# One block for the attention over heads and the feed-forward

### Which function is being tuned?

```python
x = x + xattn(layernorm(x), ctx_1024, ...)            # 2048 tokens of 512; 64 contexts of 257 keys, 16 heads
x = x + head_attention(layernorm(x), W_Q, W_K, W_V)
x = x + ffn(layernorm(x), w_gate, w_up, w_down)

def head_attention(x, W_Q, W_K, W_V):                 # within each token, over its 16 heads of 32
    Q, K, V = ((x @ W.T).reshape(B, L, H, hd) for W in (W_Q, W_K, W_V))
    tran_V = einsum('bldh,blhe->blde', softmax(swapaxes(K, -1, -2)), V)
    return einsum('blhd,blde->blhe', softmax(Q), tran_V).reshape(B, L, d)

def ffn(x, w_gate, w_up, w_down):                     # hidden 1536, int32 weights times 1/127
    h = silu(einsum('bsd,hd->bsh', x, wg)) * einsum('bsd,hd->bsh', x, wu)
    return einsum('bsh,dh->bsd', h, wd)
```

### What does the change do?

The block of the heads and that of the feed-forward become one. The feed-forward's tiles are placed by hand over memory that is free by then. The first six pieces of its weights are loaded at the heads' start, and the first eight (gate and up of the first chunk) are split during tiles 0 and 1: ScalarE scales each and then rounds it, and GpSimd computes the low part, which VectorE did before. The first 512 rows are read back from x2 at tile 10; VectorE computes their statistics and scales them in the steps of tiles 10 to 14. The last tile's step transposes them, one chunk at a time, with the split into high and low parts between its own operations. What is left of the last tile (normalising its softmax, transposing v, products, weighted sum) runs among the products of the feed-forward's chunks 0 and 1. Every SBUF tile is aligned to 64 bytes, and the scratch for dynamic DMA is set to 8192.

```diff
+        # (sync) during the heads
+            load(0, 0)
+            load(0, 1)
+            load_w(range(RING))                       # RING 6
+                if tile_of(t, i) == 0:
+                    load_w(range(RING, FIRST))            # FIRST 8
+                if tile_of(t, i) == 10:
+                    for done in x2_stored:
+                        sp.wait_ge(done.sem, done.at(1, 0))
+                    load_rows(m_xn, 0, m_x_loaded)
+                    load_w(range(FIRST, FIRST + RING))
...
+        # (gpsimd) step
+                if tile_of(t, i) in (0, 1):
+                    first_low(range(FIRST // 2 * i, FIRST // 2 * (i + 1)))
+                if tile_of(t, i) == 12:
+                    spread(0)
+            def first_low(numbers):
+                for n in numbers:
+                    pool.wait_ge(first_hi, n + 1)
+                    pool.tensor_tensor(pieces[n][2], raw[n % RING][:, :].bitcast(F32), f32(pieces[n][1]), ALU.subtract)\
+                        .then_inc(first_lo, 1)
...
+        # (scalar) step
+                if tile_of(t, i) in (0, 1):
+                    first_high(range(FIRST // 2 * i, FIRST // 2 * (i + 1)))
+            def first_high(numbers):
+                for n in numbers:
+                    scaled = raw[n % RING][:, :].bitcast(F32)
+                    act.wait_ge(w_loaded[n % RING], 16 * (n // RING + 1))
+                    act.activation(scaled, raw[n % RING][:, :], ACT.Copy, scale=scale).then_inc(first_scaled, 1)
+                    act.wait_ge(first_scaled, n + 1)
+                    act.activation(pieces[n][1], scaled, ACT.Copy).then_inc(first_hi, 1)
...
+        # (vector) step ends with prepare(tile_of(t, i))
+            def prepare(n):
+                if n == 10:
+                    dve.wait_ge(m_x_loaded.sem, m_x_loaded.at(0, 16))
+                if n in (10, 11):
+                    for i in (0, 1) if n == 10 else (2, 3):
+                        ins = dve.bn_stats(m_stats[:, i, :], m_xn[:, i, :])
+                    if n == 11:
+                        m_first.step(ins)
+                if n == 12:
+                    rows_moments(m_first)
+                if n in (13, 14):
+                    if n == 13:
+                        dve.wait_ge(m_rstd_done.sem, m_rstd_done.at(0, 1))
+                    for i in (0, 1) if n == 13 else (2, 3):
+                        ins = dve.tensor_scalar(m_xn[:, i, :], m_xn[:, i, :], m_moments[:, i, 0:1], m_rstd[:, i:i + 1],
+                                                ALU.subtract, ALU.mult)
+                    if n == 14:
+                        ins.then_inc(m_normed.sem, 1)
...
+            def low_rows(of_turn, c, bank):
+                dve.wait_ge(m_xhi.sem, m_xhi.at(of_turn, c + 1))
+                dve.tensor_tensor(m_xT[1][:, c, :], ps[:, bank, :], f32(m_xT[0][:, c, :]), ALU.subtract).then_inc(m_xlo.sem, 1)
...
+        # (tensor) step: one chunk of the first rows after k, products, q and v of the last tile
+                if tile_of(t, i) == LAST:
+                    turn_rows(0, 0, XT)
                 if there(t, i - 1):
+                    turn_v(t, i)
+                    products(t, i, DOTS)
+                if tile_of(t, i) == LAST:
+                    turn_rows(0, 1, XT)
                 if there(t, i):
                     if there(t, i + 1):
                         pe.wait_ge(x1_done.sem, x1_done.at(t, i + 2))
                     project(t, i, 0, Q, q_ready)
+                    if tile_of(t, i) == LAST:
+                        turn_rows(0, 2, XT)
                     pe.wait_ge(rows_done.sem, rows_done.at(t, i))
                     project(t, i, 2, V, v_ready)
+                if tile_of(t, i) == LAST:
+                    turn_rows(0, 3, XT)
                 if there(t, i - 1):
                     if there(t, i):
                         pe.wait_ge(k_shift.sem, k_shift.at(t, i + 1))
+                    weighted(t, i)
...
+        # (tensor) the turn of the feed-forward
+            def turn(t, more):
+                for k in range(HC):
+                    gate_up(t, k, 0)
+                    if first(t) and k == 0:
+                        turn_v(TURNS - 1, TT)
+                    if first(t) and k == 1:
+                        weighted(TURNS - 1, TT)
+                    gate_up(t, k, 1)
+                    if first(t) and k == 0:
+                        pe.wait_ge(q_shift.sem, q_shift.at(TURNS - 1, TT))
+                        pe.wait_ge(o_done.sem, o_done.at(TURNS - 1, TT - 1))
+                        pe.wait_ge(rows_done.sem, rows_done.at(TURNS - 1, TT))
+                        products(TURNS - 1, TT, 0)
+                    if first(t) and k == 1:
+                        pe.wait_ge(o_done.sem, o_done.at(TURNS - 1, TT))
+                    if k > 0:
+                        down(t, k - 1)
...
+        # (vector) the turn, heads given for the first
+                    if heads and k == 0:
+                        normalise(TURNS - 1, TT - 1, heads)
+                    dve.wait_ge(sig_done.sem, sig_done.at(t, k + 1))
+                    dve.tensor_tensor(gated[:, :], ps[:, GATE + 2 * (k % 2), :], sig[:, :], ALU.mult)\
+                        .then_inc(gated_done.sem, 1)
+                    if heads and k == 1:
+                        turn_out(TURNS - 1, TT - 1)
...
+                    if heads and k == 0:
+                        mask_products(TURNS - 1, TT - 1, 0)
...
+                    if heads:
+                        low_w(LATER.get(k, ()))
```

More of the change, by code:

```diff
@@ new lines, with __init__ @@
+class HeadWeights:
+    def __init__(self, nc, ctx, out_w, wqkv, pairs, group, keys):
+        dim = out_w.shape[1]
+        per = dim // P
+        s = Scope(nc, ctx, "w")
+        self.start = [aligned(nc.sbuf_base) + n * 64 * dim for n in range(2)]
+        space = s.pair("space", [P, 16 * dim])
+        self.turned_start = aligned(nc.sbuf_base)
+        self.cT = [s.pair(f"cT{i}", [P, per, keys]) for i in range(2)]
+        self.fold = [a[:, :].rearrange("p (c g n) -> p c g n", c=per, g=group) for a in space]
+        places = [[a[:, :, :].rearrange("p c k -> p (c k)")[:, h * dim:(h + 1) * dim] for a in pair]
+                  for pair in self.cT for h in range(2)]
+        places += [[a[:, n * dim:(n + 1) * dim] for a in space] for n in range(16)]
+        pieces = [w.rearrange("(c p) n -> c p n", p=P)[c] for w in (out_w, *wqkv) for c in range(w.shape[0] // P)]
+        assert len(pieces) == len(places)
+        self.pieces = [(src, hi, lo) for src, (hi, lo) in zip(pieces, places)]
+        self.wo = [[place[part] for place in places[:pairs]] for part in range(2)]
+        self.w3 = [[[place[part] for place in places[pairs + k * per:pairs + (k + 1) * per]] for part in range(2)]
+                   for k in range(3)]
@@ new lines, in aligned, with __init__, sb, pair @@
+def aligned(n):
+    return (n + 63) // 64 * 64
+class Area:
+    def __init__(self, nc, name, start):
+        self.nc, self.name, self.at = nc, name, aligned(start)
+    def sb(self, name, shape, dt=F32):
+        t = self.nc.alloc_sbuf_tensor_at(f"{self.name}_{name}", shape, dt, offset=self.at)
+        size = 4
+        for n in shape[1:]:
+            size *= n
+        self.at = aligned(self.at + size)
+        return t
+    def pair(self, name, shape):
+        return self.sb(name + "_hi", shape, F32R), self.sb(name + "_lo", shape, F32R)
@@ L853, in head_attention @@
     R, G, GT = P // HD, 4, 8
+    hidden = wg.shape[1]
+    HC, N, LAST = hidden // P, TT * P, TURNS * TT - 1
     with ExitStack() as ctx:
@@ L856, in head_attention @@
         wo, w3 = hw.wo, hw.w3
[L858 to L866, removed]
@@ L875, in head_attention @@
-        shifted, rstd, power = s.sb("shifted", [P, 1]), s.sb("rstd", [P, 1]), s.sb("power", [P, 1])
+        area = Area(nc, "a", nc.sbuf_base)
+        oT = [area.pair(f"oT{i}", [P, PAIRS, P]) for i in range(2)]
+        x1 = [area.sb(f"x1{i}", [P, dim]) for i in range(4)]
+        xin = [area.sb(f"xin{i}", [P, dim]) for i in range(2)]
+        xn = area.sb("xn", [P, 1, dim])
+        xT = area.pair("xT", [P, DC * P])
+        qs, ks = area.sb("qs", [P, dim]), area.sb("ks", [P, dim])
+        qT, kT, vT = area.sb("qT", [P, G * P]), area.sb("kT", [P, G * P]), area.sb("vT", [P, G * P])
@@ new lines, in heads_and_mlp @@
+        v_rows = area.sb("v_rows", [P, G, R, HD])
+        weights = area.sb("weights", [P, R, G * P])
+        gated_bias = area.sb("bias", [P, dim])
+        over = area.at
+        o_tok = [area.sb(f"o_tok{i}", [P, dim]) for i in range(2)]
+        x2o = [area.sb(f"x2o{i}", [P, dim]) for i in range(2)]
+        qmax, kmax = area.sb("qmax", [P, H]), area.sb("kmax", [P, HD])
+        sums, inv = area.sb("sums", [P, H + HD]), area.sb("inv", [P, H + HD])
+        gate_b, tanh_b = area.sb("gate", [P, 1]), area.sb("tanh", [P, 1])
@@ new lines, in heads_and_mlp @@
+        CHUNKS, PER = hidden // dim, dim // P
```

(225 more changed lines are left out.)

365 lines of the change are left out of this document (96 added, 269 removed).

### What does the profiler show before the change?

How to read it: one execution, slowest core, us unless ns; L and a number is a source line. 1 busy time by engine, 2 the same in 40 slices (tenths; PEclk the granted TensorE clock), 3 DMA queues, 4 the chain that set the end, 5 groups by cost and what they waited for, 6 DMA issues and landing times. The chain is left out here.

```text
span 1989.2 us, 36793 instructions
## 1 busy us (share of the span) xinstructions
PE 1890.2 (95%) x14096; PEld 1614.2 (81%) x14096; DVE 1047.7 (53%) x2023; ACT 668.2 (34%) x1348; POOL 546.4 (27%) x539
## 2 busy tenths in 40 slices
PE   4989999999999999999999999699999499999999
PEld 3868888988888898888889888488777388888887
DVE  6614555455455545554554555388888563333332
ACT  2324444444444444444444444111111241111111
POOL 3015334433533443354345335211111000000000
PEclk9999999999999999999999999799999699999999
DMA  6322313322322332232223314523331340101010
GB/s 227 124 89 83 94 53 106 95 71 78 106 74 63 95 95 85 63 106 82 76 75 98 93 53 138 156 64 96 95 95 43 107 159 0 64 1 63 0 43 21
DMA packets 166718, 165.63 MB, mean 83 GB/s; under 512 B 8656, under 2 KB 123984, under 8 KB 166672
## 3 DMA queue, kind: packets, MB, share of 16 engines
q1 hardware_dynamic: 162240, 156.34, 26.0%
q10 hardware_dynamic: 4432, 8.65, 1.2%
HBM read 131.14 MB, written 33.82 MB: 83 GB/s over the span
## 5 line engine op out<-in xcount | busy, mean ns | idle before, releaser
L485 POOL TENSOR_TENSOR x_prob<-x_prob,x_share 128x256 f32<-128x256 f32 x256 | 157.0, 613 | 636.4 <-DVE x_share L652 629.1
L82 PE MATMUL x_ps<-w_cT_hi,w_space_hi 128*128 128x258 f32 x1024 | 298.1, 291 | 5.7 <-DVE w_space_lo L676 5.7
L83 PE MATMUL x_ps<-w_cT_lo,w_space_hi 128*128 128x258 f32 x1024 | 289.5, 283 | 0.0
L84 PE MATMUL x_ps<-w_cT_hi,w_space_lo 128*128 128x258 f32 x1024 | 288.3, 282 | 0.0
L676 DVE TENSOR_TENSOR w_space_lo<-x_ps,w_space_hi 128x512 fp32r<-128x512 f32 x256 | 164.5, 685 | 125.5 <-ACT w_space_hi L775 92.5
L669 DVE COPY x_mix<-x_ps 128x512 f32<-128x512 f32 x256 | 176.0, 688 | 89.2 <-PE x_ps L84 89.2
L82 PE MATMUL x_ps<-x_pT_hi,x_cn_hi 128*128 128x512 f32 x512 | 211.7, 413 | 1.4 <-DVE x_mix L669 1.4
L82 PEld LDWEIGHTS x_ps<-w_cT_hi,w_space_hi 128*128 128x128 f32 x1024 | 193.6, 189 | 12.6 <-DVE w_space_lo L676 8.8
L84 PE MATMUL x_ps<-x_pT_hi,x_cn_lo 128*128 128x512 f32 x512 | 202.3, 395 | 0.0
L83 PE MATMUL x_ps<-x_pT_lo,x_cn_hi 128*128 128x512 f32 x512 | 202.3, 395 | 0.0
L764 ACT ACTIVATE x_prob<-x_ps,x_negmax 128x257 f32<-128x257 f32 x256 | 122.1, 477 | 238.4 <-DVE x_negmax L647 238.3
(11 more groups left out here) (163 smaller groups left out, 3543.5 us busy)
## 6 DMA issues: line engine op xcount, KB each, us to landing
e_raw_T<-ctx_T SPq DMA_DIRECT2D x64, 514.0 KB, 3.9
e_raw_n<-ctx_nat SPq DMA_DIRECT2D x64, 512.0 KB, 3.5
q<-q_q ACTq DMA_DIRECT2D x16, 512.0 KB, 2.8
e_q<-q SPq DMA_DIRECT2D x16, 512.0 KB, 4.1
o_hi<-x_o_hi SPq DMA_DIRECT2D x32, 256.0 KB, 2.6
o_lo<-x_o_lo SPq DMA_DIRECT2D x32, 256.0 KB, 3.1
a_oT_hi<-o_hi SPq DMA_DIRECT2D x16, 512.0 KB, 4.3
a_oT_lo<-o_lo SPq DMA_DIRECT2D x16, 512.0 KB, 5.5
```

The lines of the kernel that those rows point to most:

```text
L82: pe.matmul(out, lhs[0], rhs[0], start=start, stop=False)
L83: pe.matmul(out, lhs[0], rhs[1], start=False, stop=False)
L84: return pe.matmul(out, lhs[1], rhs[0], start=False, stop=stop)
L485: pool.tensor_tensor(prob[:, i, 0:KT * P], prob[:, i, 0:KT * P], share[:, i:i + 1].to_broadcast([P, KT * P]), ALU.mult)\
```

### What were the times without the change?

| | before |
|---|---|
| median of 3 runs | 1990.41 us (1988.97 to 1990.78) |
| the profiled execution's own time | 1991.07 us |
| its span | 1989.2 us |
| PE (TensorE) busy | 1890.2 us, 95% |
| DVE (VectorE) busy | 1047.7 us, 53% |
| ACT (ScalarE) busy | 668.2 us, 34% |
| POOL (GpSimd) busy | 546.4 us, 27% |
| mean granted TensorE clock | 0.983 |

### What was predicted before the run?

At the seam TensorE was not the bound: it waited for VectorE and for rows stored, loaded and normalised. 32.2 + 3.0 - 3.4 - 3 - 1 = 27.8 us gained, so 1962.6 us, range 1953 to 1973.

### Did it help?

Run time went down by 1.3%.

The changed kernel takes 1964.49 us (median of 4 runs, 1962.15 to 1966.49) beside 1989.9 us of the kernel before (median of 4 runs, the three above and one more): a ratio of 0.9871, 95% interval 0.9859 to 0.9882, or 25.4 us less. The profiled execution's span is 1962.8 us, 26.4 us shorter than before, at a mean granted clock of 0.989.

A forecast was written before the change was run, and what follows sets the result against it.

The forecast's parts named there:

- The main cause: Between heads and feed-forward: first feed-forward products follow the heads at once, so 32.2 us of the 36.00 us seam go.
- 3.0 us of clock afterwards: Feed-forward products from 1586 us, over 4 and the next 10 us: without the pause, full clock returns 2.0 + 1.0 us.
- 1 us for the last tile: Start of the feed-forward: the last tile's normalising is not quite hidden behind the first 24 products, costing 1 us.
- The cost of VectorE's added work: In the heads: half of 6.9 us of statistics, scaling and low parts shows as TensorE waiting, 3.4 us lost.
- The cost of ScalarE's two passes: Heads, tiles 0 and 1: high parts of eight weight pieces delay two tiles by 1.5 us each, 3 us lost.
- the total of 27.8 us: Whole kernel: net gain of 27.8 us, giving 1962.6 us; chance of faster 0.95.
- The strongest way to a slower kernel: Heads: VectorE's added work breaks TensorE's stream, 100 us of work take 200, about 2063 us; chance of slower 0.03.

### Why the prediction held, and which of its terms did not

**The main cause is as forecast.** The kernel is 25.4 us faster mainly because TensorE no longer waits, and no longer loses its clock, between the heads and the feed-forward: there it gained 32.4 us, of which other places took some back. The forecast took the idle part of a 36 us seam (32.2 us after halving the work left in it), added 3.0 us of clock afterwards and took off 1 us for the last tile: 34.2 us. From the last tile's transposes to those of the second feed-forward turn the trace went from 149.4 to 117.0 us, 32.4 us. The waits for the first feed-forward rows, 17.3 and 3.7 us, are gone. With the last tile's attention alone put back ahead of the feed-forward, the kernel took 1974.7 us instead of 1964.5, and that stretch 129.3 us. So 20.1 us of it come, by subtraction, from having the first rows and weights ready, and 12.3 us from running the last tile among the first products (0.7 us of them from the last tile's own step). The 1 us set aside for the last tile's normalising was not needed: no such wait stands among the first products. The 1.8 us short of the forecast are partly a longer wait in the last tile: TensorE waits 2.7 us there, before 1.4, for the low part of the tile's rows, since VectorE first does 1.9 us of scaling for the feed-forward. The 32.4 may hold some help that the forecast did not count: with the alignment of the tiles alone in the kernel before, this stretch took 146.7 us, 2.7 less.

**The clock was part of it, as argued.** In the kernel before, the products from 1586 to 1590 us had a granted clock of 0.50 after the pause, the lower of its two levels (1.2 and 2.4 GHz); with the change the first feed-forward products run at 1.00. This part came with the moving of the last tile: with its attention put back ahead of the feed-forward, the first 4 us of feed-forward products had 0.50 again. The Trainium skill's page "TensorE: Matmul & The Clock Gate" (Part 1) gives the array's clock an idle state of 1.2 GHz and a busy one of 2.4 GHz and says that activity releases the throttle. The trace agrees, with 0.50 in the 4 us after each of two pauses (before at the seam, after in tile 11) and 1.00 in the filled stretches. Not every pause cost clock: after the wait of 2.7 us in the last tile the next 3 us had 1.00 in the changed kernel, and 0.50 after the same wait in the run with the statistics one step later.

**The cost of VectorE's added work was mis-sized, and its mechanism was wrong.** The forecast let half of 6.9 us of statistics, scaling and low parts show as TensorE waiting, 3.4 us, because VectorE is 83% busy in the heads (33.19 of 40.00 us). The statistics and the first half of the scaling cost the tiles where they stood nothing (17.06 to 17.08 us for tiles 12 to 14, the steady tile being 17.06), while the second half of the scaling, ahead of the last tile's own rows, cost the longer wait named above. What cost 7.5 us beside a steady tile was the wait in front of it: at the end of tile 10's step VectorE stood 7.9 us for a read-back that was issued only 2 us after the wait began, TensorE stood 4.5 us behind it, and the clock fell for the products that followed. With the same statistics taken one step later the kernel took 1957.3 us, 7.2 less, and the long tile was gone. The step that failed is that it counted busy time and not the order: VectorE works through its instructions in order, and here its wait for one transfer held up the next tile's low part, which TensorE needed, and all else behind it.

**The cost of ScalarE's two passes was right in sum.** The high parts of eight weight pieces were forecast to delay two tiles by 1.5 us each, 3 us; tiles 1 and 2 took 18.13 and 19.01 us beside 17.06, 1.1 and 1.9 us more, 3.0 in all. With the same pieces split two a step in tiles 10 to 13 those tiles returned to 17.03 and 17.07 us, and the kernel took 1961.2 us.

**The alignment was left out.** The forecast gave the 64-byte alignment of the tiles no time at all. Alone, in the kernel before, it made 1982.6 us of 1990.8, 8.2 us (ratio 0.9954, 0.9938 to 0.9971). What it does in the changed kernel is inferred, since the change without its alignment was not run. Over the fifteen tiles of the heads up to the last the changed kernel is 3.1 us ahead (258.6 us before, 266.0 after, of which the 7.5 and 3.0 us above are losses); the alignment alone made 258.6 into 255.6. The steady tile is the same in both, 17.06 and 17.07 us beside 17.27, and the key projection's products follow each other at 0.226 us in both, before at 0.233, so these 3.1 us are very likely the alignment's. The changed kernel also reaches the heads 2.1 us earlier, with the alignment alone 1.3 us. That stays open: the changed kernel and three variants of it, equal up to there, differ by 1.7 us at this mark.

So the total of 27.8 us came near the measured 25.4 (26.4 between the two traces) partly because misses went against each other: 4.1 us more lost at the read-back (7.5 beside 3.4), 1.8 us less from the seam and 0.7 us in the later turns, against 5.2 us (2.1 ahead of the heads and 3.1 in their tiles) that were not counted and of which the 3.1 look like the alignment. That the total came so near is in part luck. The strongest way to a slower kernel, TensorE's stream broken so often that its clock falls for 100 us of the heads, happened once, in one tile.

### What carries over to other kernels?

When two stages with a pause between them are merged, price the pause by what TensorE does in it and by the clock after it, and then walk through every in-order engine that the early work was given to: here busy time that fitted into its gaps was free, and a wait for a transfer that was issued in the same step was not. Issue a load at least one step ahead of the first instruction that waits for it, and give the helper engine of a tight loop a few short pieces a step rather than four at once. A line about alignment in the same change is a change of its own and deserves a run of its own.

### What was not expected of the hardware?

Aligning SBUF tiles to 64 bytes shortened a stream of three-pass products by itself. In the kernel before, the twelve products of the heads' key projection follow each other at 0.233 us (1437.00 to 1439.56 us, 11 steps); with the alignment alone at 0.226 us (1450.95 to 1453.44), and in the changed kernel as well (1453.07 to 1455.56). The profile page's busy time of TensorE fell with the alignment alone from 1890.2 to 1883.8 us. Not every such stream gained: the twelve gate products of a chunk were at 0.227 us already in the kernel before (1702.05 to 1704.55, 11 steps), and from the second turn's transposes to the end both kernels take 305.3 us. Where in SBUF the tiles lay before is in no trace, and which operand makes the difference was not tried.
